# A cross-attention, self-attention and expert kernel: three of four value copies on Pool, and another order on Pool, VectorE and ScalarE in self-attention

## The diff under test

Three things change in self-attention. Pool fills three of the four value blocks of a tile, and ScalarE one (two each before). On Pool the filling of the blocks of tile i-2 stands ahead of the subtraction of tile i, no longer behind it. On VectorE the row maximum of tile i stands ahead of the addition to x (`x_att`) of tile i-6. On ScalarE the copies of the last position scores are written at the end of `attend(i)` where they stood at the start of the next step's `cross`; between these two places there is no other instruction.

```diff
+POOL_HEADS = 3
 # Pool
             def attend(i, n, on):
                 slot = n % 2
-                if on(0):
-                    pool.wait_ge(mx_done, i + 1)
-                    if on(2):
-                        pool.wait_ge(e_done, i - 1)
-                    pool.tensor_tensor(z_sb[:, slot, :]..., sc[:, slot, :]..., mx..., ALU.subtract).then_inc(z_done, 1)
                 if on(2):
...
                         pool.wait_ge(o_ps, i - 3)
                     pool.wait_ge(v_done, i - 1)
                     spread_values(pool, 0, i - 2, slot).then_inc(vblk_pool, 1)
-                    pool.wait_ge(z_done, cap(i + 1))
-                    pool.wait_ge(vblk_pool, 2 * (i - 2) + 1)
-                    spread_values(pool, 1, i - 2, slot).then_inc(vblk_pool, 1)
-                    pool.wait_ge(vblk_pool, 2 * (i - 2) + 2)
+                    pool.wait_ge(z_done, min(i, TILES))
+                    if i <= 3:
+                        pool.wait_ge(xb_done, i + MERGE + 2 - 6)
+                    pool.wait_ge(vblk_pool, POOL_HEADS * (i - 2) + 1)
+                    for h in range(1, POOL_HEADS):
+                        spread_values(pool, h, i - 2, slot).then_inc(vblk_pool, 1)
+                    pool.wait_ge(vblk_pool, POOL_HEADS * (i - 1))
+                if on(0):
+                    pool.wait_ge(mx_done, i + 1)
+                    if on(2):
+                        pool.wait_ge(e_done, i - 1)
+                    pool.tensor_tensor(z_sb[:, slot, :]..., sc[:, slot, :]..., mx..., ALU.subtract).then_inc(z_done, 1)
 # ScalarE, cross
-                if on(POS_AT + 1):
+                if on(POS_AT + 1) and i <= MERGE:
                     keep_positions(i - POS_AT - 1)
 # ScalarE, attend
-                    for h in range(2, HG):
+                    for h in range(POOL_HEADS, HG):
                         last = spread_values(act, h, i - 2, slot)
...
                     act.activation(e_sb[:, other, :], z_sb[:, other, :], ACT.Exp, scale=1.0 / math.sqrt(HD)).then_inc(e_done, 1)
+                if i + MERGE - POS_AT < TILES:
+                    keep_positions(i + MERGE - POS_AT)
 # VectorE, attend
+                if on(0):
+                    dve.wait_ge(sc_done, i + 1)
+                    dve.tensor_reduce(mx[:, slot, :], heads(sc[:, slot, :]), AX, ALU.max).then_inc(mx_done, 1)
                 if on(6):
                     dve.wait_ge(a_ps, i - 5)
                     dve.wait_ge(xb_done, i - 5)
                     dve.tensor_tensor(at(x_all, i - 6), a_ps_t, at(x_all, i - 6), ALU.add).then_inc(x_att, 1)
-                if on(0):
-                    dve.wait_ge(sc_done, i + 1)
-                    dve.tensor_reduce(mx[:, slot, :], heads(sc[:, slot, :]), AX, ALU.max).then_inc(mx_done, 1)
 # TensorE, ahead of the product with the value blocks
-                    pe.wait_ge(vblk_pool, 2 * (j - 2))
+                    pe.wait_ge(vblk_pool, POOL_HEADS * (j - 2))
```

More of the change, by code:

```diff
@@ L454, in attend @@
                 slot = n % 2
-                if on(0):
-                    pool.wait_ge(mx_done, i + 1)
-                    if on(2):
-                        pool.wait_ge(e_done, i - 1)
-                    pool.tensor_tensor(z_sb[:, slot, :].rearrange("p (h j) -> p h j", h=HEADS), sc[:, slot, :].rearrange("p (h j) -> p h j", h=HEADS),
-                                       mx[:, slot, :].unsqueeze(2).broadcast_to([P, HEADS, S]), ALU.subtract).then_inc(z_done, 1)
                 if on(2):
@@ L467, in attend @@
                     spread_values(pool, 0, i - 2, slot).then_inc(vblk_pool, 1)
-                    pool.wait_ge(z_done, cap(i + 1))
-                    pool.wait_ge(vblk_pool, 2 * (i - 2) + 1)
-                    spread_values(pool, 1, i - 2, slot).then_inc(vblk_pool, 1)
-                    pool.wait_ge(vblk_pool, 2 * (i - 2) + 2)
+                    pool.wait_ge(z_done, min(i, TILES))
[9 more added lines that the diff above has]
+                        pool.wait_ge(e_done, i - 1)
+                    pool.tensor_tensor(z_sb[:, slot, :].rearrange("p (h j) -> p h j", h=HEADS), sc[:, slot, :].rearrange("p (h j) -> p h j", h=HEADS),
+                                       mx[:, slot, :].unsqueeze(2).broadcast_to([P, HEADS, S]), ALU.subtract).then_inc(z_done, 1)
             merged(cross, 7, attend, MERGE + 2, 2)
```

## What the kernel has to compute

```python
# x (128, 32, 128), context (128, 257, 128); 16 heads of 8
x = x + cross_attention(layernorm(x), context)      # linear attention, no softmax
# the part the change touches: self-attention over 32 tokens of each batch
xn = layernorm(layernorm(x)) * gamma + beta
q, k, v = heads(xn @ Wq.T + bq), heads(xn @ Wk.T + bk), heads(xn @ Wv.T + bv)
p = heads(pos_emb @ Wpos.T)
score = (einsum('bthd,bshd->bhts', q + u, k) + rel_shift(einsum('bthd,phd->bhtp', q + v_bias, p))) / sqrt(8)
ctx = einsum('bhts,bshd->bthd', softmax(score), v)
x = x + (ctx @ Wout.T + bout)
x = x + experts(layernorm(x))                       # 8 routed, top 2, and 2 shared
```

## Where the time went without the edit

| what | value |
|---|---|
| median of three runs | 468.46 us (467.53 to 471.03) |
| the profiled execution, its span | 471.76 us, 469.6 us |
| TensorE, VectorE, ScalarE, Pool busy over the span | 93%, 75%, 48%, 50% |
| TensorE, VectorE, ScalarE, Pool busy of the 40 us from 240 to 280 us | 33.77, 24.06, 30.14, 17.77 us |
| the same from 280 to 320 us | 33.33, 31.55, 32.45, 24.52 us |
| granted TensorE clock in these two stretches | 0.93, 0.98 of full speed |

### Profiler output for the unedited kernel

How to read it: one execution, slowest core, us unless ns; L and a number is a source line. 1 busy time by engine, 2 the same in 40 slices (tenths; PEclk the granted TensorE clock), 3 DMA queues, 4 the chain that set the end, 5 groups by cost and what they waited for, 6 DMA issues and landing times.

```text
span 469.6 us, 18886 instructions
## 1 busy us (share of the span) xinstructions
PE 435.0 (93%) x7202; PEld 339.9 (72%) x7202; DVE 353.0 (75%) x1457; ACT 227.2 (48%) x645; POOL 235.9 (50%) x433
## 2 busy tenths in 40 slices
PE   6999999999999999998698878787699999999996
PEld 6988999988888888885354556554377677777675
DVE  6877777776667766666555668875699999999994
ACT  1123444444455444553667868876344444444442
POOL 5756666665655556644535355664233433333331
PEclk8899999999999999997759989999799999999999
DMA  5786333355434678342236553300000000000000
GB/s 157 236 226 184 97 94 95 95 140 157 141 105 123 165 217 246 102 121 62 91 118 174 144 147 107 92 5 3 1 13 17 19 17 14 17 18 17 19 19 23
DMA packets 50409, 45.09 MB, mean 96 GB/s; under 512 B 3792, under 2 KB 42384, under 8 KB 50192
## 3 DMA queue, kind: packets, MB, share of 16 engines
q1 hardware_dynamic: 49920, 43.79, 32.4%
q10 hardware_dynamic: 400, 0.10, 0.1%
HBM read 31.19 MB, written 10.58 MB: 89 GB/s over the span
## 4 chain that ended last, share of the span: by engine, by line
PE 84%; ACT 6%; issue 5%; DVE 3%; POOL 1%; DMA 0%; ACTq 0%; DVEq 0%; POOLq 0%
PE psum L1059 8%; PE psum L862 7%; PE psum L863 6%; PE psum L932 6%; PE psum L1048 6%; PE psum L1049 6%; PE psum L963 4%; PE psum L1037 3%; PE psum L1045 3%; PE psum L928 3%; PE psum L943 3%; PE psum L912 3%; PE psum L1019 3%; PE psum L984 2%; PE psum L1003 2%
## 5 line engine op out<-in xcount | busy, mean ns | idle before, releaser
L478 POOL TENSOR_TENSOR arena<-arena,half 128x1 f32<-128x1 f32 x32 | 17.5, 548 | 83.6 <-DVE arena L826 83.6
L459 POOL TENSOR_TENSOR arena<-arena 128x512 f32<-128x512 f32 x32 | 33.5, 1047 | 43.6 <-DVE arena L764 43.6
L862 PE MATMUL psum<-arena 128*128 128x129 f32 x256 | 53.1, 289 | 0.0
L720 DVE SCALAR_TENSOR_TENSOR arena<-row_sb,arena,psum 128x128 f32<-128x128 f32 x128 | 36.6, 377 | 17.5 <-PE psum L932 17.4
L863 PE MATMUL psum<-arena 128*128 128x129 f32 x256 | 49.5, 274 | 0.0
L501 ACT ACTIVATE pos_st<-psum 128x512 f32<-128x512 f32 x32 | 19.1, 597 | 54.3 <-PE psum L963 54.2
L425 POOL TENSOR_TENSOR arena<-arena,half 128x1 f32<-128x1 f32 x32 | 17.5, 548 | 51.9 <-DVE arena L679 51.9
L1059 PE MATMUL psum<-w_sb,arena 128*128 128x128 f32 x320 | 41.1, 275 | 1.7 <-ACT arena L579 1.7
L862 PEld LDWEIGHTS psum<-arena 128*128 128x128 f32 x256 | 40.4, 198 | 1.0 <-DMA arena<-piece_scratch 0.2
L1059 PEld LDWEIGHTS psum<-w_sb,arena 128*128 128x128 f32 x320 | 38.4, 192 | 2.8 <-ACT arena L579 2.2
L863 PEld LDWEIGHTS psum<-arena 128*128 128x128 f32 x256 | 38.9, 192 | 0.0
(11 more groups left out here) (149 smaller groups left out, 1244.7 us busy)
## 6 DMA issues: line engine op xcount, KB each, us to landing
arena<-in_ctx_main SPq DMA_DIRECT2D x32, 512.0 KB
pos_scratch<-pos_st SPq DMA_DIRECT2D x32, 256.0 KB, 3.2
pos_sb<-pos_scratch SPq DMA_DIRECT2D x64, 128.0 KB, 2.9
k_blk<-k_all SPq DMA_DIRECT2D x64, 32.0 KB
out_x<-x_all SPq DMA_DIRECT2D x32, 64.0 KB, 1.5
pos_sb<-in_mask SPq DMA_DIRECT2D x1, 1028.0 KB, 5.1
arena<-piece_scratch SPq DMA_DIRECT2D x64, 9.1 KB
w_sb<-in_weights SPq DMA_DIRECT2D x1, 964.0 KB, 7.1
```

The costliest lines, as they stand in the source:

```text
L459: pool.tensor_tensor(z_sb[:, slot, :].rearrange("p (h j) -> p h j", h=HEADS), sc[:, slot, :].rearrange("p (h j) -> p h j", h=HEADS), mx[:, ...
L720: dve.scalar_tensor_tensor(t_sb[:, slot, b, :], ROW("xbv"), g_sb[:, slot, b, D:GW], t_bank[:, b * D:(b + 1) * D], ALU.mult, ALU.add).then_ ...
L862: mm(o, c_sb[:, slot, b, 0, 0:D], c_sb[:, slot, b, 0, :], start=True, stop=False)
```

## Timing with the edit

Change in run time: -0.97%.

The changed kernel takes 465.73 us (median of 20 runs, 463.32 to 469.57), the kernel before 469.96 us (20 runs). The ratio is 0.9903, with a 95% interval of 0.9882 to 0.9923: about 1% faster, 4.2 us by the medians and 4.6 us by the ratio.

The account below looks back on a forecast made before the run. Self-attention was taken to be set by chains of waits between engines, with no engine full. Early steps 2 us plus late steps 4 us made 6 us less: 462.5 us, between 459 and 466.5.

Parts of the forecast that it names:

- What the late product waits for: Late self-attention steps: the value product waits for Pool's second value copy, ending 302.04 against 302.14, not for ScalarE as profiled.
- The late step: Steps after position scores: maximum and subtraction leave the two-step chain; 2.5 us falls to 2.2 to 2.3, 4 us over twenty.
- TensorE's waits: Self-attention: TensorE's stalls near 275 and 290 us stay as they are.
- The early steps: Steps with position scores, 3.2 us: one value copy fewer saves at most 0.31 each, some 2 us over seven undisturbed steps.
- The sum: Whole kernel: 2 + 4, or 6 us less, giving 462.5 us; faster by over 1% had chance 0.60, within 1% 0.36.
- the drain of the last six tiles: End of self-attention: the last six steps stay as they are.
- the experts: The part after self-attention: stays as it is.

## Looking back

### Why the prediction was right, and where its sum was off

The main cause of the gain is that TensorE's product with the value blocks no longer waits for Pool. Before, Pool copied the values behind the subtraction of the running step, and in the 18 steps between the 8th and the 26th tile's addition to x (the late steps, without position scores) the product's weight loads waited 7.3 us for these copies; with the copies ahead of the subtraction they waited for none. Put in alone, this order on Pool took the kernel to 466.99 us, ratio 0.9920 (0.9893 to 0.9947), and the 18 late steps from 48.11 to 45.36 us. All orders without the new split of the copies gave 0.9905 (0.9876 to 0.9935), which can't be told from the whole change's 0.9903; the split without the orders made the kernel slower, 1.0058 (1.0027 to 1.0089).

- **What the late product waits for: right.** The forecast was that the profile names the wrong engine: it named ScalarE's copy, but Pool's second copy ended 0.10 us ahead of the product's matmuls. In 14 of the 18 late steps the product's first weight load started 0.07 us after Pool's last copy. With three copies behind the subtraction the product again started 0.10 us after the last of them, and the late steps grew to 52.56 us; with the copies ahead of it they fell.
- **The late step: the gain was put too small.** 2.2 to 2.3 us was forecast from 2.5. Steps in which TensorE has none of its long waits (undisturbed ones) fell from 2.36 to 2.51 us to 2.0 us. The sum of VectorE's five operations, 2.2 us, was taken for the limit; their rows overlap by up to 0.08 us each, so that they stand end to end in 2.0 us, and TensorE's own matmuls leave next to no room either.
- **TensorE's waits: the step that failed.** The stalls of TensorE were to stay as they are. Had they, the 18 late steps would have given 18 times 0.4, about 7 us; they gave 2.5 us. TensorE's long idle times with nothing to wait for grew from 4.1 to 8.5 us.
- **What these waits are: loads of TensorE's code.** They stand at fixed places of its program, 123 matmul records apart; counted with the weight loads and the instructions that wait on semaphores, each stands at the same place, 193 to 195, after a multiple of 256 instructions, and still does with 64 instructions more at the start, which moved the places by 31 records. The 58 packets of the queue that brings code hold 16.4 KB each (0.95 MB / 58), one for every 257 of TensorE's instructions, and there were 50, again one for 257, in a kernel that leaves out half of the score and value matmuls. A packet started 2.3 to 2.5 us ahead of each of the nine resumptions. With a faster step TensorE reaches the end of a block earlier, and the next one isn't there. In the kernel with half of these matmuls the packet started 4.0 to 5.8 us ahead of each block's end in the late steps, no such wait was left, and the 18 steps took 37.04 us. That before the waits for Pool gave most of the blocks time to arrive is argued from this, not tested.
- The Trainium skill, "Runtime: NRT & Kernel Launch", section "Instruction fetch mechanics", says that code comes in blocks of 16 KiB or 256 instructions, fetched while the block before is executed, and that crossing a boundary is mostly hidden. The trace agrees with the size of the blocks; that it is hidden doesn't hold for this TensorE, which waited 0.3 to 1.2 us at nine of its boundaries.
- **The early steps: right for one step, too much in the sum.** A step with position scores was to lose at most 0.31 us by one copy fewer on ScalarE, seven of them 2 us. Undisturbed ones went from 3.19 to 2.90 us. But the six measured steps gave 0.98 us in all; others took 3.23 and 3.26 us, and the stall on position matmuls, at a block's end too, grew from 0.76 to 1.05 us. With the split alone the six steps took 20.86 us, no less than before. In the whole kernel the split shows no gain; in the late steps it shortens TensorE's waits for ScalarE ahead of the output projection from 6.0 to 3.4 us, and the waits for code grow from 5.4 to 8.5 us. What holds the undisturbed early step at 2.90 us wasn't tested; with half of the score and value matmuls it stayed there.
- **The sum: inside its range partly by luck.** 6 us less were forecast (2 + 4), 4.2 us came by the medians; the time lies 3.2 us over the forecast, because the kernel before was also 1.5 us slower over 20 runs than over the three that the sum started from. The chance of 0.60 went to faster by over 1%; the ratio of 0.9903 lies just within 1%. In the late steps two errors partly cancel: the undisturbed step gained twice the 0.2 us, and the waits for code took much of it back. Of the parts that can be compared between the two traces, early steps gave 1.0, late ones 2.5, the drain of the last six tiles 0.7, which was to stay as it is, and the experts took 0.6 back, which the change doesn't touch.
- **What the traces add to the late steps.** Some of the 2.5 us is the clock of the profiled execution: its mean was 0.96 of full speed (2.4 GHz) before and 1.00 after, and one step of before, the next after a wait of 1.62 us, ran at 0.50 (1.2 GHz) and took 2.98 us, some 0.5 us more than an undisturbed one. Two traces of the same instructions differed by 0.6 us in the 18 steps.
- **The two orders don't add up.** VectorE's early maximum alone gave 0.9951 (0.9916 to 0.9986); it too removes most of the product's wait for Pool, 7.3 to 0.6 us. With Pool's order alone most steps are 2.36 us; with both orders and the split they are 2.0 us, and the 18 steps still take 45 us, as far as the sums of waits show because TensorE waits 8.5 us for code there and 5.6 us with Pool's order alone. TensorE passed the ends of ten blocks in the late steps every 4.4 us on average in the three kernels with Pool's new order, whatever their undisturbed step; that the supply of code sets this pace is likely, not shown. How much shorter the steps could be made before nothing more is gained wasn't tried.

### What to carry to other kernels

Check the named releaser of a wait against the ends of everything that the instruction waits for, over several steps: the true one ends the same short time ahead in most of them (here 0.07 us, in 14 of 18). Put work that only depends on old data (the copies) ahead of work that waits for the running step (the subtraction) on an engine that runs in order. In an unrolled kernel of many small matmuls, look for waits of TensorE without a releaser, and count its instructions between them: here they stood at multiples of 256, and took back most of what a shorter chain gave.

### What was not expected of the hardware

- TensorE waited 0.32 to 1.20 us at nine of the ten block ends in 18 steps for its own code, at multiples of 256 instructions (123 matmul records apart); a block of 16.4 KB was usable only 2.3 to 2.5 us after its packet started (2.2 to 3.1 us in six places of the kernel with 16 more matmuls). At the tenth, where the packet had started 2.8 us earlier, it didn't wait.
- With 78 instead of 142 matmul and load instructions in a step of 2.0 us, these waits vanished from the late steps: the packets started 4.0 to 5.8 us ahead of the blocks' ends.
